# Attention on head pairs, with queries rotated in place and the softmax division moved behind the value matmul

**Profile.** The page is one execution under the profiler, slowest core; times in us unless marked ns, Lnnn a source line. Parts: engine busy times, 40 slices in busy tenths (PEclk is TensorE's granted clock), DMA queues, the critical chain, the costliest instruction groups (busy, mean ns, idle before and its releaser), DMA issues.

```text
span 567.4 us, 10828 instructions
## 1 busy us (share of the span) xinstructions
PE 464.3 (82%) x3138; PEld 339.8 (60%) x3152; DVE 442.8 (78%) x1694; ACT 314.7 (55%) x1043; POOL 179.6 (32%) x218
## 2 busy tenths in 40 slices
PE   0965799947879898998998898989888883579995
PEld 0743677635657566666666676666666653457763
DVE  5796766657798898898998978988989689866661
ACT  1418433324567667777686685777766750643331
POOL 2005771005261362351622612614412000477200
PEclk9965799986799999999999998999989996579998
DMA  9932220000000000000000000000000020322102
GB/s 308 381 83 63 79 75 25 1 0 2 1 1 0 2 1 1 0 0 0 0 0 0 0 0 0 0 0 0 0 2 0 2 75 1 73 78 77 36 1 75
DMA packets 17905, 20.47 MB, mean 36 GB/s; under 512 B 5840, under 2 KB 16208, under 8 KB 17616
## 3 DMA queue, kind: packets, MB, share of 16 engines
q1 hardware_dynamic: 14656, 13.01, 7.0%
q0 software_dynamic: 3072, 6.30, 4.1%
q10 hardware_dynamic: 144, 0.76, 0.3%
HBM read 15.87 MB, written 4.19 MB: 35 GB/s over the span
## 4 chain that ended last, share of the span: by engine, by line
PE 45%; DVE 31%; issue 9%; ACT 7%; POOL 4%; DMA 3%; ACTq 0%; SPq 0%; DVEq 0%; POOLq 0%
PE bank L518 11%; DVE bufA L1149 11%; PE bank L590 5%; PE bank L605 5%; POOL bufB L312 4%; PE bank L612 4%; PE bank L627 3%; PE bank L604 3%; PE bank L637 3%; DVE bufC L1162 2%; DVE bufB L1171 2%; PE bank L505 2%; PE bank L481 2%; DVE bufC L1213 2%; ACT bufC L807 2%
## 5 line engine op out<-in xcount | busy, mean ns | idle before, releaser
L343 POOL TENSOR_TENSOR bufA<-q_raw,const 64x512 f32<-64x512 f32 x32 | 50.9, 1590 | 171.1 <-ACT q_raw L789 162.1
L312 POOL DMA_INDIRECT bufB<-gather_table,token_u x64 | 64.5, 1007 | 105.9 <-DVE token_u L995 87.3
L805 ACT ACTIVATE bufC<-bufB,nmax 128x128 f32<-128x128 f32 x128 | 51.9, 406 | 71.7 <-DVE nmax L1171 71.7
L1149 DVE TENSOR_TENSOR bufA<-q_raw,const 64x512 f32<-64x512 f32 x96 | 84.6, 881 | 7.5 <-ACT q_raw L789 4.8
L605 PE MATMUL bank<-bufC,bufA 128*128 128x256 f32 x256 | 79.1, 392 | 0.0
L604 PE MATMUL bank<-bufC,bufA 128*128 128x128 f32 x256 | 53.9, 293 | 27.6 <-DVE bufA L1149 26.0
L814 ACT COPY bufB<-bank 128x384 f32<-128x384 f32 x128 | 61.3, 479 | 21.5 <-PE bank L612 20.5
L612 PE MATMUL bank<-const,bufC 128*128 128x128 f32 x384 | 67.1, 285 | 5.2 <-DVE bufC L1162 4.7
L518 PE MATMUL bank<-bufA,bufB 128*128 128x256 bf16 (+1 forms) x370 | 63.7, 329 | 5.1 <-issue 4.5
L604 PEld LDWEIGHTS bank<-bufC,bufA 128*128 128x128 f32 x256 | 41.7, 196 | 42.7 <-issue 24.8
L1162 DVE TENSOR_SCALAR bufC<-bufC,rinv 128x256 f32<-128x256 f32 x128 | 48.3, 377 | 22.4 <-PE bank L605 22.2
(11 more groups left out here) (133 smaller groups left out, 854.1 us busy)
## 6 DMA issues: line engine op xcount, KB each, us to landing
w_gu<-gate_up_dram SPq DMA_DIRECT2D x1, 4096.0 KB, 12.5
w_down<-down_dram SPq DMA_DIRECT2D x1, 2048.0 KB, 16.9
gather_table<-xn SPq DMA_DIRECT2D x2, 1024.0 KB, 10.2
x<-x_dram SPq DMA_DIRECT2D x4, 256.0 KB, 6.2
gather_table<-wdense SPq DMA_DIRECT2D x2, 512.0 KB, 3.8
bufB<-gather_table,token_u POOLq DMA_INDIRECT x64, 2.7
const<-shape_constants_dram ACTq DMA_DIRECT2D x1, 741.5 KB, 5.2
result<-x SPq DMA_DIRECT2D x1, 640.0 KB, 3.7
```

The costliest lines, as they stand in the source:

```text
L312: nc.gpsimd.indirect_dma_start(out=rows[:, j, :], out_offset=None, in_=table, in_offset=bass.IndirectOffsetOnAxis(ap=token_u[:, j:j + 1], ...
L1149: vec.tensor_tensor(out, q_raw[q, :, :], (cos_q if part < 2 else sin_q)[q].unsqueeze(1).to_broadcast([D, 2, T]), ALU.mult).then_inc(s_qrot, 1)
```

**Old kernel.**

| what | before |
|---|---|
| device time, median of 3 | 568.01 us (567.26 to 569.12) |
| the profiled execution | 569.2 us, span 567.4 us |
| busy in the span: TensorE / VectorE / ScalarE / GpSimd | 464.3 / 442.8 / 314.7 / 179.6 us |
| first start of the first and the last score matmul (L604) | 139.2 and 446.4 us |
| chain that ended last, by engine | PE 45%, DVE 31%, issue 9%, ACT 7%, POOL 4%, DMA 3% |

**Computes.**

```python
x = x + 0.5 * ffn(layernorm(x))
x = x + attention(layernorm(x))
x = x + 0.5 * ffn(layernorm(x))

# attention: B, T, C = 8, 256, 128; 16 query heads, 4 key/value heads, D = 64
q, k = rope(q), rope(k)        # concat([x1*cos - x2*sin, x1*sin + x2*cos]), x1 = even, x2 = odd columns
att = einsum('bhtd,bhsd->bhts', q, k) / sqrt(D)
att = softmax(where(causal, att, -inf))
y = einsum('bhts,bhsd->bhtd', att, v)
return y @ Wo
```

**Change tried.** Heads go in pairs, one head from each of two key/value groups, 64 rows each of one 128-row tile. A query is rotated for good: VectorE multiplies it by cos, four DMAs exchange its 32-row halves, GpSimd multiplies the exchanged copy by sin, VectorE adds. Keys stand once, and a score matmul contracts 64 rows. The two heads of a pair have their own PSUM banks, and the four score matmuls of a pair are issued alternately for the two heads. The probabilities are no longer multiplied by the inverse sums: GpSimd widens the inverses of a pair to 64 columns each, TensorE transposes them to rows (two blocks), ScalarE copies them out of PSUM, and VectorE multiplies y by them on its way out of PSUM, in place of ScalarE's copy. The copies of new keys and values out of PSUM go from ScalarE to VectorE, and v is read where it lands. All projections share one PSUM bank. Ahead of the first batch, VectorE copies keys and values before it normalises the remaining tokens.

The core of the diff (the functions that fall away stand above):

```diff
         assert ROW * 2 == 3 * C
         yw = bufB[:, :].bitcast(bf16).rearrange("p (j k c) -> p j k c", k=3, c=C)
         far_onehot = bufA[:, 0:PAIRS * P // 2].bitcast(bf16).rearrange("p (j t) -> p j t", t=P)
...
+            def swap_halves(b, g, copied):
+                wait(sp, s_pcopy, copied)
+                for h in range(4):
+                    dst = slice(32 * h, 32 * h + 32)
+                    src = slice(32 * (h ^ 1), 32 * (h ^ 1) + 32)
+                    sp.dma_start(q_swap[dst, g % 2, :, :], q_raw[src, g % 2, :, :]).then_inc(s_swap[g % 2], 16)
...
+            def attention_step(b, p, last=False):
+                if p in Q_STEP and not (last and p > 3):
+                    nb, g = Q_STEP[p]
+                    swap_halves(b + nb, g, use(b, f"q{g}", last) + 1)
...
+            def rotate_keys(b, j, slot, copied, free):
...
                 part.then_inc(s_kpart, 1)
...
-                last.then_inc(s_kr, 1)
+                wait(pool, s_proj, free)
+                nc.gpsimd.tensor_tensor(kd[:, j, :], kt1.rearrange("p g a r -> p (g a r)"),
+                                        kt2.rearrange("p g a r -> p (g a r)"), ALU.add).then_inc(s_kr, 1)
             def sines(b, g):
-                wait(pool, s_qc, b * G + (g + 1))
-                wait(pool, s_kr, (b + 1) * TPB + (1 if g == 3 and not isinstance(b, int) else 0))
...
+                wait(pool, s_swap[g % 2], (b * 2 + (g // 2 + 1)) * 64)
+                nc.gpsimd.tensor_tensor(q_swap[:, g % 2, :, :], q_swap[:, g % 2, :, :],
+                                        sin_q.unsqueeze(1).to_broadcast([P, 2, T]), ALU.mult).then_inc(s_qsin, 1)
+            def widen(b, p):
+                wait(pool, s_rinv, b * PAIR + (p + 1))
+                wait(pool, s_rtr, b * PAIR + (p - 1))
+                inverse = rinv[:, p % 4, :, :].rearrange("p k j -> p j k").unsqueeze(3).to_broadcast([P, TPB, 2, D])
+                one = ones_col.unsqueeze(2).unsqueeze(3).to_broadcast([P, TPB, 2, D])
+                nc.gpsimd.tensor_tensor(inv_wide[:, p % 2, :, :, :], inverse, one, ALU.mult).then_inc(s_wide, 1)
+            def attention_batch(b, slot, last=False, first=False):
+                sines(b, 1)
+                if not first:
+                    widen(b, -1)
+                widen(b, 0)
+                if not last:
+                    rotate_keys(b + 1, 0, 1 - slot, use(b, "kv0") + 1, use(-1 if first else b - 1, "kT0") + 1)
+                sines(b, 2)
+                widen(b, 1)
+                if not last:
+                    rotate_keys(b + 1, 1, 1 - slot, use(b, "kv1") + 1, use(-1 if first else b - 1, "kT1") + 1)
+                widen(b, 2)
+                widen(b, 3)
+                sines(b, 3)
+                widen(b, 4)
+                widen(b, 5)
+                if not last:
+                    sines(b + 1, 0)
+                widen(b, 6)
...
+            def k_transposes(b, j, use_at):
                 wait(pe, s_kr, b * TPB + (j + 1))
-                if j == 1:
-                    wait(pe, s_qc, b * G + 1)
-                for g in range(G):
-                    last = nc.tensor.transpose(bank[2 + j][:, g * P:(g + 1) * P],
-                                               kd[:, j, g, :, :].rearrange("p a d -> p (a d)"), ident)
-                last.then_inc(s_ktr, 1)
...
+            def qk(b, p, slot, first):
+                if p % 2 == 0:
+                    wait(pe, s_qrot, b * QG + (p // 2 + 1))
+                if p == 0:
+                    wait(pe, s_pcopy, use(-1 if first else b - 1, "kT1") + 1)
+                wait(pe, s_max, b * H + (2 * p - 1))
+                halves = (slice(0, D), slice(D, P))
+                banks = [bank[S_BANK[p % 2][k]] for k in range(2)]
+                for k in range(2):
+                    mm(banks[k][:, 0:P], qT[halves[k], p, 0:P], kT[halves[k], slot, p // 4, 0:P],
+                       start=True, stop=True)
+                for k in range(2):
+                    last = mm(banks[k][:, P:3 * P], qT[halves[k], p, P:T], kT[halves[k], slot, p // 4, :],
+                              start=True, stop=True)
+                last.then_inc(s_qk, 1)
+            def p_transposes(b, h):
+                wait(pe, s_exp, b * H + (h + 1))
+                wait(pe, s_pt, b * H + (h - 1))
                 for t in range(3):
-                    last = nc.tensor.transpose(bank[4 + k % 2][:, t * P:(t + 1) * P],
-                                               pr[:, k % 4, t * P:(t + 1) * P], ident)
+                    last = nc.tensor.transpose(bank[4 + h % 2][:, t * P:(t + 1) * P],
+                                               pr[:, h % 4, t * P:(t + 1) * P], ident)
                 last.then_inc(s_tr, 1)
...
+            def inverse_rows(b, p):
+                wait(pe, s_wide, b * PAIR + (p + 1))
+                wait(pe, s_y, b * PAIR + p)
+                for j in range(TPB):
+                    last = nc.tensor.transpose(bank[6][:, T + j * P:T + (j + 1) * P],
+                                               inv_wide[:, p % 2, j, :, :].rearrange("p k d -> p (k d)"), ident)
+                last.then_inc(s_rtr, 1)
+            def pv(b, p, slot):
                 wait(pe, s_pt, b * H + (2 * p + 2))
-                wait(pe, s_y, b * HB + p)
-                if p == 0:
-                    wait(pe, s_v, b + 1)
-                g = 2 * (p % HB) // (H // G)
+                q = p % PAIR
                 for kt in range(TPB):
                     for k in range(2):
+                        g = 2 * (q // 4) + k
                         o = bank[6][k * D:(k + 1) * D, :]
-                        q = pT[:, (2 * p + k) % 4, :]
-                        last = mm(o[:, 0:T] if kt == 0 else o[:, P:T], v[:, kt, g * D:(g + 1) * D],
-                                  q[:, 0:T] if kt == 0 else q[:, T:3 * P], start=(kt == 0), stop=(kt == TPB - 1))
+                        pt = pT[:, (2 * p + k) % 4, :]
+                        last = mm(o[:, 0:T] if kt == 0 else o[:, P:T],
+                                  kvn[slot][:, kt, G * D + g * D:G * D + (g + 1) * D],
+                                  pt[:, 0:T] if kt == 0 else pt[:, T:3 * P], start=(kt == 0), stop=(kt == TPB - 1))
                 last.then_inc(s_pv, 1)
...
+                def attention_step(b, p, slot, first=False, last=False, tail=False):
+                    if not tail:
+                        qk(b, p, slot, first)
+                    if (p >= 1 or not first) and (p < 1 or not tail):
+                        p_transposes(b, 2 * p - 2)
+                    if not tail and p in Q_STEP and not (last and p > 3):
+                        nb, g = Q_STEP[p]
+                        q_proj(b + nb, g, use(b, f"q{g}", last))
+                    if (p >= 2 or not first) and (p < 2 or not tail):
+                        inverse_rows(b, p - 2)
+                        pv(b, p - 2, slot if p >= 2 else 1 - slot)
+                    if not tail and not last:
+                        if p in (1, 2):
+                            kv_proj(b + 1, p - 1, use(b, f"kv{p - 1}"))
+                        if p in (4, 6):
+                            k_transposes(b + 1, p // 2 - 2, use(b, f"kT{p // 2 - 2}"))
+                    if (p >= 1 or not first) and (p < 1 or not tail):
+                        p_transposes(b, 2 * p - 1)
+                    if p >= 3 or not first:
+                        o_proj(b, p - 3)
...
+                def copy_inverse(b, p):
+                    wait(act, s_pv, b * PAIR + (p + 1))
+                    wait(act, s_y, b * PAIR + (p - 1))
+                    nc.scalar.copy(inv_rows[:, p % 2, :], bank[6][:, T:2 * T]).then_inc(s_rb, 1)
+                def attention_step(b, p, first=False, last=False, tail=False):
+                    before_first = first and p == 0
+                    if not before_first:
+                        copy_p(b, 2 * p - 2)
+                    if not tail:
+                        exps(b, 2 * p)
+                        if p in Q_STEP and not (last and p > 3):
+                            nb, g = Q_STEP[p]
+                            copy_q(b + nb, g, use(b, f"q{g}", last))
+                    if not before_first:
+                        copy_p(b, 2 * p - 1)
+                    if p >= 2 or not first:
+                        copy_inverse(b, p - 2)
+                    if not tail:
+                        exps(b, 2 * p + 1)
+                        if p == 0 and not last:
+                            copy_x(b + 1, use(-1 if first else b - 1, "kv1") + 1)
...
+                def cosines(b, g, copied):
+                    wait(dve, s_pcopy, copied)
+                    vec.tensor_tensor(qT[:, 2 * g:2 * g + 2, :], q_raw[:, g % 2, :, :],
+                                      cos_q.unsqueeze(1).to_broadcast([P, 2, T]), ALU.mult).then_inc(s_qcos, 1)
+                def add_sines(b, g):
+                    wait(dve, s_qcos, b * QG + (g + 1))
+                    wait(dve, s_qsin, b * QG + (g + 1))
```

(225 more changed lines are left out.)

199 lines of the change are left out of this document (46 added, 153 removed).

**Effect.** Faster: a run takes 5.0% less time than it did.

The kernel takes 538.95 us (median of 4, 538.48 to 542.61), beside 568.45 us for the kernel before on the same chip: a ratio of 0.950, 95% interval 0.945 to 0.954. The profiled executions have spans of 536.7 and 567.4 us.

The account below looks back on a forecast made before the run. TensorE was taken to decide, at some 3.7 us a pair. A pair at 4.0 to 4.1 us saves about 48 us over 64 pairs, less some 6 us at the start: 525 us, range 500 to 553.

Parts of the forecast that it names:

- the size of the overlap: Score matmuls in TensorE: two 64-row halves run side by side like the 64-column halves, 0.66 us a pair less.
- TensorE's list: TensorE's work in the attention: some 3.7 us a pair by the records, and TensorE decides.
- The two extra transposes: TensorE's transposes of the inverses to rows: they cost 0.21 us, as three take 0.32.
- VectorE came out right: VectorE in the attention: some 2.7 us busy a pair, from 4.2 before.
- The pace: Attention, time of a pair of heads: 4.0 to 4.1 us instead of 4.80, about 48 us saved over 64 pairs.
- slack for the in-order lists: Attention: the step from some 3.7 us of TensorE work to 4.0 to 4.1 us a pair.
- the 1.14 times the busiest engine: Attention before the change: in-order lists hold each other up, so the pace is about 1.14 times the busiest engine.
- The start: Ahead of the attention: VectorE waits for key and value copies, first queries go through DMAs; some 6 us lost.
- the end: Work behind the last scores: the prediction had no term for it.
- The way to the slower side: Attention: 64-row halves don't overlap and GpSimd delays the inverses; 4.95 us a pair, 584 us; slower had chance 0.08.

**Why the prediction came out as it did.**

The forecast was 525 us, within 500 to 553, and 538.95 was measured: the direction held, the gain was 29.5 us instead of 43.

**The main cause of the gain is that the score matmuls of two heads run side by side in the two 64-row halves of TensorE.** With nothing but this undone, scores over 128 rows with zeros in the other head's rows, the kernel took 570.45 us instead of 538.95: 31.5 us, as much as the whole net gain. The moved division is the second part: put back on the probabilities, it made the kernel take 550.99 us, 12.0 more. What is left with both undone took 587.7 us, 20 more than before, so the rest of the change (rotation with DMAs, lists by pairs, moved copies) is paid for by these two.

**The step that failed is the size of the overlap: 0.66 us a pair was forecast, 0.45 measured, 0.35 net.** The prediction let the two 64-row halves do what the two 64-column halves do in the value matmuls, and took off half of the 1.32 us of two heads' scores. Its own row doesn't give half: the value matmuls of a pair, over as many columns, took 0.87 us to their modelled end and 0.80 to the next start, which leaves 0.45 to 0.52 of the 1.32. That is about what came: two heads one after the other take 1.31 us, side by side 0.86. Besides, the output projection ahead of them takes 0.54 us to the next start instead of 0.44, with another shape of matmul behind it, for which the sum had no term; net 0.35. The Trainium skill's page "TensorEngine Tiling (Array Packing)", section "Tiling Modes", says that changing the tiling mode drains TensorE. The 0.10 us here is in line with that. The Trainium skill's page "TensorEngine Tiling (Array Packing)", section "Theoretical Speedup", gives "Up to 2×" for a small dimension of at most 64. Here it was 1.31 / 0.86 = 1.5.

**TensorE's list was therefore too short in the sum.** Some 3.7 us busy a pair was forecast. From 180 to 390 us TensorE is busy 200.5 of 210 us, which at 4.22 us a pair is 4.0. The 0.31 us by which the overlap was overrated is about the whole difference, 20 us over 64 pairs. The two extra transposes, forecast at 0.21, take 0.31 to the start of the value matmuls behind them; but some 0.1 of this is a change of shape that the kernel before had too (there the last score matmul took 0.53 us to the next start with value matmuls behind it, 0.44 with transposes). VectorE came out right: 2.7 us forecast, 127.2 of 210 us measured, 2.6 a pair.

**The pace, forecast at 4.0 to 4.1 us a pair, was 4.22, and two errors in it partly cancelled.** On top of 3.7 us of work the prediction put 0.3 to 0.4 us of slack for the in-order lists, with no row behind it; the 1.14 times the busiest engine that held before would have given 4.2. Measured are 4.0 us busy and 0.2 idle. So that the time came as near as it did is in part luck: the slack was overrated and made up for a part of the missing work.

The prediction did not follow the new path either. In the changed kernel VectorE's multiplication of y also waits for the scores and exponentials of the next pair, though it needs neither, and TensorE's next rows of inverses wait for the PSUM bank that it reads. TensorE stood there for 9.6 us in the trace. With these waits moved to the row maximum behind it the kernel took 528.97 us, 10.0 less, at 4.05 us a pair. That this is the pace that was forecast is no support for the forecast, as TensorE's work there is 3.9 us a pair and not 3.7.

**The start was about right, the end was left out.** 6 us were forecast for the later start, with no row behind them, and 7.3 measured, with 0.6 of it from the part ahead of the attention. VectorE waits 4.00 us for the first key/value projection, so the statistics of the other tokens start at 132.2 us instead of 124.0; that this makes the start later was read from the trace and not tried:

```profile
128.64 0.69 DVE L1208 COPY hT<-bank 128x512 f32<-128x512 f32 x1 [4.00 <-PE bank L620]
```

Behind the last scores 3.2 us more are spent, of which the sum had nothing. (Some 1.4 of them are a matter of the mark: before, the last head's scores start at 446.4 us and its partner's at 444.9; now both heads of the last pair start together.) There the last pair's rows of inverses and value matmuls stand behind the first transposes of the next normalisation in TensorE's list, and TensorE idles 3.33 us ahead of those; that this is the cause was read from the trace and not tried:

```profile
422.73 1.12 PE L429 MATMUL bank<-const,xn 128*128 128x128 f32 x4 [3.33 <-DVE xn L958]
423.63 0.63 PE L671 MATMUL bank<-const,inv_wide 128*128 128x128 f32 x2
424.20 1.55 PE L684 MATMUL bank<-bufB,bufC 128*64 128x256 f32 x8
```

Behind this idle time the granted clock is also lower, 0.50, which is 1.2 of 2.4 GHz, and the value matmuls take 1.55 us; before, at 1.00, the last pair's took 0.87. The stretch of these value matmuls (columns as in the first table):

```profile
424.20:425.70 1.50, 1.50 (x10) 0.79 (x9) 0.00 (x0) 0.00 (x0) 0.00 (x0) 0.50 0.00 0
```

Together the attention saved 41 us instead of 48, the start cost 7.3 instead of 6 and the end 3.2 instead of nothing. That is 11.5 of the 14 us by which the forecast was too low; the rest is rounding and the difference between profiled executions and medians.

**The way to the slower side did not come.** It joined two things: that the 64-row halves would not overlap, and that GpSimd would delay the inverses. They do overlap, and TensorE waited for GpSimd's widening 0.2 us in all. For both together 584 us were forecast, at 4.95 us a pair; without the overlap alone the kernel took 570.45 us, at 4.68 us a pair. What a late GpSimd would have added was not tried.

What stays open is which piece of the rest costs the 20 us (18.6 between the profiled executions). In the kernel with both parts undone 9.2 us are a later start (148.4 against 139.2 us) and 1.8 a longer end; its score matmuls start over 315 us instead of 307. These 8 us were not divided further.

**What to carry to other kernels.**

A contraction of 64 rows that leaves half of TensorE empty is worth pairing where TensorE sets the pace, as it did here once the other engines were relieved. Price it by what a like pair of matmuls took in a row (0.80 to 0.87 us here, and 0.86 came), not by half, and add a change of shape. A detour that puts more work on the fullest engine can still pay (12 us here), when it takes another engine's step out of a loop in which the fullest engine waits. And look for every wait that an instruction carries for its successor: a wait that it doesn't need itself delays all that hangs on it, 10 us here.

**What the runs showed of the hardware.**

Behind the f32 output projection, 64-row scores start about 0.10 us later than 128-row ones: 0.54 us from its first start instead of 0.44. The first records of two score matmuls in the two row halves start 0.007 us apart. From start to next start, two f32 score matmuls in the two row halves take 0.32 us for 128 columns and 0.54 for 256, the latter with the change of shape back behind it; one over 128 rows takes 0.23 and 0.43. After 3.33 us without work the granted clock of TensorE was 0.50 (1.2 of 2.4 GHz), and the same value matmuls took 1.55 us instead of 0.87. A DMA of 64 KB, one of four that exchange 32-row bands within SBUF, landed 2.0 us after its issue, by the median of 128.
